# A transformer layer on eight cores: skewed layer-norm tiles, and activation loads issued one block earlier

### Which function is being tuned?

```python
x = _layernorm(x + attention(x))          # local window + 64 pooled latents, gated
def ffn(xf):                              # xf: (S, 1024)
    sg = xf @ shared_gate_w.T             # (S, 2048)
    su = xf @ shared_up_w.T
    shared_out = silu(sg) * su @ shared_down_w.T
    topk_idx, w, _ = _route(xf, router_w, correction_bias)   # 4 of 16 experts
    combine = zeros((S, E)).at[arange(S)[:, None], topk_idx].add(w)
    g = einsum('sc,ech->esh', xf, gate_w) # all 16 experts, h = 256
    u = einsum('sc,ech->esh', xf, up_w)
    hw = silu(g) * u * combine.T[:, :, None]
    return shared_out + einsum('esh,ehc->sc', hw, down_w)
x = _layernorm(x + ffn(x))
```

### Which lines change?

In `phase15` the loop body is cut into five steps: L1 (load, statistics), L2 (logarithm and exponential for the reciprocal deviation), L3 (the negative scaled mean), L4 (normalise, cast, store f32), L5 (transpose, stage, store bf16, router logits). Round i emits L1 of tile i, L2 of tile i-1, L3 of i-2, L4 of i-3, L5 of i-4. The small statistics tiles get four buffers, the cast tile two; `y1stage` keeps one. In `phase2` and `phase3` the load of block tb+1's `y1s` is issued at the top of block tb; in `phase3` a buffer's reuse now waits for the matmuls that read it.

```diff
-        bnst = S("bnst", [128, 12], F32)
-        mv = S("mv", [128, 2], F32)
+        bnst = S("bnst", [128, 4, 12], F32)
+        mv = S("mv", [128, 4, 2], F32)
...
-        y1bf = S("y1bf", [128, 1024], BF16)
+        y1bf = S("y1bf", [128, 2, 1024], BF16)
...
+        for i in range(16 + 4):
+            if i < 16:
+                L1(i)
+            if 0 <= i - 1 < 16:
+                L2(i - 1)
+            if 0 <= i - 2 < 16:
+                L3(i - 2)
+            if 0 <= i - 3 < 16:
+                L4(i - 3)
+            if 0 <= i - 4 < 16:
+                L5(i - 4)
...
-        for tb in range(8):
+        def emit_y1s_load(tb):
             sl = tb % 2
             w = list(self.tk_yfsp_all)
             if y1s_rel[sl] is not None:
                 w.append(y1s_rel[sl])
-            ldy_a = st_y1s.dma(P, "sy", y1s[:, sl, 0:4, :],
...
+            a = st_y1s.dma(P, "sy", y1s[:, sl, 0:4, :],
...
+        ldy_toks = {0: emit_y1s_load(0)}
+        for tb in range(8):
+            sl = tb % 2
+            ldy_a, ldy_b = ldy_toks[tb]
+            if tb + 1 < 8:
+                ldy_toks[tb + 1] = emit_y1s_load(tb + 1)
...
+        ldy3_toks = {0: emit_y1s3_load(0)}
+        for tb in range(8):
+            sl = tb % 2
+            ldy = ldy3_toks[tb]
+            if tb + 1 < 8:
+                ldy3_toks[tb + 1] = emit_y1s3_load(tb + 1)
...
                 rot_u.release(slu, ve, ve.n)
+            y1s_rel[sl] = (pe, pe.n)
```

More of the change, by code:

```diff
@@ L1041, in phase15 @@
         y0r = S("y0r", [128, 4, 1024], F32)
-        bnst = S("bnst", [128, 12], F32)
-        mv = S("mv", [128, 2], F32)
-        lnv = S("lnv", [128, 1], F32)
-        rstd = S("rstd", [128, 1], F32)
-        nmr = S("nmr", [128, 1], F32)
+        bnst = S("bnst", [128, 4, 12], F32)
+        mv = S("mv", [128, 4, 2], F32)
+        lnv = S("lnv", [128, 4], F32)
+        rstd = S("rstd", [128, 4], F32)
+        nmr = S("nmr", [128, 4], F32)
         y1f = S("y1f", [128, 4, 1024], F32)
-        y1bf = S("y1bf", [128, 1024], BF16)
+        y1bf = S("y1bf", [128, 2, 1024], BF16)
         y1stage = S("y1stage", [128, 2, 4, 128], BF16)
@@ L1080, in phase15, with L1 @@
         st_y1fmsp = self.new_stream("yfsp", 4)
-        for t in range(16):
+        vmv_a = [0] * 16
+        vrs_a = [0] * 16
+        vnm_a = [0] * 16
+        vy1b_a = [0] * 16
+        mv_rel = [None] * 4
+        nmr_rel = [None] * 4
+        y1bf_rel = [None, None]
+        def L1(t):
             sl = t % 4
@@ L1090, in phase15 @@
                               d["y0_sp"][t][:, 512:1024], waits=w)
-            P.op("ve", lambda e, sl=sl: e.bn_stats(out=bnst[:, 0:6],
+            P.op("ve", lambda e, sl=sl: e.bn_stats(out=bnst[:, sl, 0:6],
                                                    in_=y0r[:, sl, 0:512]),
                  waits=[ldt0])
-            P.op("ve", lambda e, sl=sl: e.bn_stats(out=bnst[:, 6:12],
+            P.op("ve", lambda e, sl=sl: e.bn_stats(out=bnst[:, sl, 6:12],
                                                    in_=y0r[:, sl, 512:1024]),
@@ L1097, in phase15 @@
             P.drain("ve")
[L1098 to L1102, removed]
-            P.drain("se")
-            P.op("se", lambda e: e.activation(out=rstd[:], in_=lnv[:],
-                                              func=AF.Exp, scale=-0.5), inc=se)
@@ L1106, in phase15 @@
[L1106 to L1117, removed]
+            wagg = [mv_rel[sl]] if mv_rel[sl] is not None else []
@@ new lines, in L1, with L2 @@
+            P.op("ve", lambda e, sl=sl: e.bn_aggr(out=mv[:, sl, :],
+                                                  in_=bnst[:, sl, :]),
+                 waits=wagg, inc=ve)
+            vmv_a[t] = ve.n
+        def L2(t):
+            sl = t % 4
+            P.op("se", lambda e, sl=sl: e.activation(
+                out=lnv[:, sl:sl + 1], in_=mv[:, sl, 1:2],
+                func=AF.Ln, bias=self.epsv[:, 0:1]),
+                waits=[(ve, vmv_a[t]), self.tk_eps])
+            P.drain("se")
+            P.op("se", lambda e, sl=sl: e.activation(
+                out=rstd[:, sl:sl + 1], in_=lnv[:, sl:sl + 1],
+                func=AF.Exp, scale=-0.5), inc=se)
+            vrs_a[t] = se.n
+            mv_rel[sl] = (se, se.n)
@@ new lines, in L3, with L4 @@
+        def L3(t):
+            sl = t % 4
+            w = [(se, vrs_a[t])]
+            if nmr_rel[sl] is not None:
+                w.append(nmr_rel[sl])
+            P.op("ve", lambda e, sl=sl: e.tensor_scalar(
+                out=nmr[:, sl:sl + 1], in0=mv[:, sl, 0:1],
+                scalar1=rstd[:, sl:sl + 1], scalar2=-1.0,
+                op0=OP.mult, op1=OP.mult), waits=w, inc=ve)
+            vnm_a[t] = ve.n
+        def L4(t):
+            sl = t % 4
+            sb2 = t % 2
+            wy1 = [(ve, vnm_a[t])]
+            if y1f_rel[sl] is not None:
+                wy1 += y1f_rel[sl]
+            P.op("se", lambda e, sl=sl: e.activation(
+                out=y1f[:, sl, :], in_=y0r[:, sl, :], func=AF.Identity,
+                scale=rstd[:, sl:sl + 1], bias=nmr[:, sl:sl + 1]),
+                waits=wy1, inc=se)
@@ L1118, in phase15 @@
             y0r_rel[sl] = (se, se.n)
+            nmr_rel[sl] = (se, se.n)
             P.drain("se")
-            P.op("se", lambda e, sly=sly: e.copy(out=y1bf[:], in_=y1f[:, sly, :]),
-                 inc=se)
-            vy1b = se.n
+            wbf = [y1bf_rel[sb2]] if y1bf_rel[sb2] is not None else []
+            P.op("se", lambda e, sl=sl, sb2=sb2: e.copy(
+                out=y1bf[:, sb2, :], in_=y1f[:, sl, :]), waits=wbf, inc=se)
+            vy1b_a[t] = se.n
             tks0 = st_y1sp.dma(P, "sy", d["y1_sp"][t][:, 0:512],
-                               y1f[:, sly, 0:512], waits=[(se, vy1b)])
+                               y1f[:, sl, 0:512], waits=[(se, vy1b_a[t])])
@@ L1125, in phase15, with L5 @@
             tks1 = st_y1sp.dma(P, "sy", d["y1_sp"][t][:, 512:1024],
-                               y1f[:, sly, 512:1024], waits=[(se, vy1b)])
-            y1f_rel[sly] = [tks0, tks1]
+                               y1f[:, sl, 512:1024], waits=[(se, vy1b_a[t])])
+            y1f_rel[sl] = [tks0, tks1]
+        def L5(t):
+            sb2 = t % 2
             yst_w = [(s, s.n) for s in st_y1fmsp.sems] if t > 0 else []
             if self.p15_mode < 1:
-                continue
+                return
@@ L1131, in phase15 @@
             for g2 in range(2):
                 slot, w2 = rot_bt2.acquire()
-                w2 = list(w2) + [(se, vy1b)] + yst_w
+                w2 = list(w2) + [(se, vy1b_a[t])] + yst_w
                 for i in range(4):
                     fc = g2 * 4 + i
[L1136 to L1139, removed]
+                    P.op("te", lambda e, sl2=slot, i=i, fc=fc, sb2=sb2:
+                         e.transpose(
+                             ps_bt[sl2][:, i * 128:(i + 1) * 128],
+                             y1bf[:, sb2, fc * 128:(fc + 1) * 128],
+                             self.ident[:]),
+                         waits=w2 if i == 0 else (), inc=pe if i == 3 else None)
@@ L1145, in phase15 @@
                 rot_bt2.release(slot, se, se.n)
+            y1bf_rel[sb2] = (pe, pe.n)
             vstage = se.n
@@ L1361, in phase2 @@
                 w.append(y1s_rel[sl])
-            ldy_a = st_y1s.dma(P, "sy", y1s[:, sl, 0:4, :],
[L1363 to L1367, removed]
+            a = st_y1s.dma(P, "sy", y1s[:, sl, 0:4, :],
+                           d["y1fm_sp"][:, 0:4, tb * 256:(tb + 1) * 256],
+                           waits=w)
+            b = st_y1s.dma(P, "sy", y1s[:, sl, 4:8, :],
+                           d["y1fm_sp"][:, 4:8, tb * 256:(tb + 1) * 256],
+                           waits=w)
+            return [a, b]
+        ldy_toks = {0: emit_y1s_load(0)}
[4 more added lines that the diff above has]
+                ldy_toks[tb + 1] = emit_y1s_load(tb + 1)
             hw_ve = [0] * 16
@@ L1554, in phase3, with emit_y1s3_load @@
         h_prev3 = [0, 0]
-        for tb in range(8):
+        def emit_y1s3_load(tb):
             sl = tb % 2
@@ L1560, in phase3 @@
                 w.append(y1s_rel[sl])
[L1561 to L1567, removed]
+            a = st_y1s3.dma(P, "sy", y1s[:, sl, 0:4, :],
+                            d["y1fm_sp"][:, 0:4, tb * 256:(tb + 1) * 256],
+                            waits=w)
+            b = st_y1s3.dma(P, "sy", y1s[:, sl, 4:8, :],
+                            d["y1fm_sp"][:, 4:8, tb * 256:(tb + 1) * 256],
+                            waits=w)
+            return [a, b]
+        ldy3_toks = {0: emit_y1s3_load(0)}
[4 more added lines that the diff above has]
+                ldy3_toks[tb + 1] = emit_y1s3_load(tb + 1)
             h_ve = [0] * 16
```

### Where does the old version spend its time?

One profiled execution on the slowest core, in us unless ns is written; L12 is line 12 of the kernel. 1 busy time (PEld: TensorE's weight loads), 2 busy tenths in 40 slices (PEclk: granted clock), 3 DMA queues, 4 the chain that ended last, 5 costly groups with the idle time before them and its releaser, 6 DMA issues. The chain is left out here.

```text
span 2862.9 us, 33464 instructions; the slowest of 8 cores (2835.9 to 2862.9 us)
## 1 busy us (share of the span) xinstructions
PE 1721.8 (60%) x11368; PEld 1057.1 (37%) x11368; DVE 820.9 (29%) x2083; ACT 645.3 (23%) x1693; POOL 201.9 (7%) x329
## 2 busy tenths in 40 slices
PE   0858586764434450001129779789779756677776
PEld 0424232332111110000017557557557534455554
DVE  0172736456443440001132222222222211122122
ACT  0264645545222110013311001001001001122121
POOL 1000000000011111100000000000000000000000
PEclk9968687776666665555559899889889878888898
DMA  9643444334977875653335555555555653211112
GB/s 166 100 75 54 74 74 74 60 52 91 151 171 182 176 148 138 134 130 107 102 118 181 191 184 177 184 184 176 185 183 170 199 178 123 81 52 52 52 66 75
DMA packets 185652, 363.15 MB, mean 127 GB/s; under 512 B 30272, under 2 KB 89984, under 8 KB 183952
## 3 DMA queue, kind: packets, MB, share of 16 engines
q0 software_dynamic: 94048, 182.90, 30.2%
q1 hardware_dynamic: 91440, 178.11, 19.0%
HBM read 367.69 MB, written 79.69 MB: 156 GB/s over the span
## 5 line engine op out<-in xcount | busy, mean ns | idle before, releaser
L1397 PE MATMUL ps_g<-y1s,gw_sb 128*128 128x256 bf16 x2048 | 259.0, 282 | 118.1 <-DMA y1s<-y1fm_sp 118.1
L1397 PEld LDWEIGHTS ps_g<-y1s,gw_sb 128*128 128x128 bf16 x2048 | 195.8, 101 | 160.1 <-issue 119.5
L1452 DVE TENSOR_TENSOR h_sb<-sg_sb,ps_u 128x512 bf16<-128x512 bf16 x128 | 88.0, 687 | 581.8 <-PE ps_u L1410 581.8
L1410 PE MATMUL ps_u<-y1s,uwb 128*128 128x256 bf16 x2048 | 250.4, 277 | 0.0
L1448 ACT ACTIVATE sg_sb<-ps_g 128x512 bf16<-128x512 f32 x128 | 76.4, 597 | 752.5 <-PE ps_g L1397 752.5
L1433 PE MATMUL ps_rt<-dwb,hwst 128*128 128x512 bf16 x1024 | 241.9, 379 | 1.2 <-DVE hwst L1462 0.5
L1573 PE MATMUL ps_g<-y1s,sgw 128*128 128x256 bf16 x1024 | 143.9, 287 | 159.9 <-DMA y1s<-y1fm_sp 159.9
L1136 PE MATMUL ps_b<-ident,y1bf 128*128 128x128 bf16 x128 | 16.2, 306 | 361.1 <-ACT y1bf L1120 361.1
L1410 PEld LDWEIGHTS ps_u<-y1s,uwb 128*128 128x128 bf16 x2048 | 203.7, 100 | 27.4 <-issue 0.8
L1573 PEld LDWEIGHTS ps_g<-y1s,sgw 128*128 128x128 bf16 x1024 | 104.6, 103 | 180.0 <-issue 163.6
L1136 PEld LDWEIGHTS ps_b<-ident,y1bf 128*128 128x128 bf16 x128 | 12.4, 137 | 362.5 <-issue 362.5
(11 more groups left out here) (181 smaller groups left out, 2089.4 us busy)
## 6 DMA issues: line engine op xcount, KB each, us to landing
dwb<-dwbf_sp POOLq DMA_DIRECT2D x128, 512.0 KB, 3.7
uwb<-uwbf_sp SPq DMA_DIRECT2D x128, 512.0 KB, 3.6
ring<-x_all POOLq DMA_DIRECT2D x64, 512.0 KB, 8.9
xres<-x_own SPq DMA_DIRECT2D x16, 512.0 KB, 14.5
gw_sb<-gate_w POOLq DMA_DIRECT2D x4, 2048.0 KB, 35.7
stg<-down_w POOLq DMA_DIRECT2D x16, 512.0 KB, 7.7
y_sp<-y0b SPq DMA_DIRECT2D x16, 512.0 KB, 5.6
dwbf_sp<-stg POOLq DMA_DIRECT2D x16, 512.0 KB, 3.2
```

The lines of the kernel that those rows point to most:

```text
L1397: e.matmul(ps_g[:, mh * 256:(mh + 1) * 256], self.gw_sb[:, e_i, cc, mh * 128:(mh + 1) * 128], y1s[:, sl, cc, :], start=(cc == 0), stop=(cc ...
L1410: e.matmul(ps_u[:, mh * 256:(mh + 1) * 256], uwb[:, su, cc, mh * 128:(mh + 1) * 128], y1s[:, sl, cc, :], start=(cc == 0), stop=(cc == 7)),
L1452: P.op("ve", lambda e, sgsl=sgsl: e.tensor_tensor(out=h_sb[:], in0=sg_sb[:, sgsl, :], in1=ps_u[:], op=OP.mult), waits=[(se, silu_prev), (p ...
```

### What were the times without the change?

| what | value |
|---|---|
| median of 2 runs | 2880.19 us (2872.04 to 2888.34) |
| the profiled execution | 2864.49 us, span 2862.9 us on the slowest core |
| TensorE busy, VectorE busy, ScalarE busy | 60%, 29%, 23% of the span |
| `phase15`: first y0r issue, first and last transposes | 1257.7, 1268.8, 1454.6 us |
| ScalarE work of one `phase15` tile (L1100 to L1165) | 4.0 us |
| `phase2`: first gate matmuls, last up matmuls | 1490.6, 2325.2 us |
| `phase3`: first gate matmuls, last up matmuls | 2382.0, 2834.9 us |
| idle of TensorE before L1397 and before L1573, ended by the load of y1s | 118.1 us (8 times), 159.9 us (8 times) |
| issue to landing of y1s loads, median | 4.0 us |
| issue to landing of 512 KB y_sp<-y0b stores, uwb loads | 5.6 us, 3.6 us |

### Faster or slower?

The edit saved 5.0% of the run time.

The changed kernel takes 2735.98 us (median of 13 runs) against 2872.43 us for the kernel before (10 runs); the ratio is 0.9497, with a 95% interval of 0.9461 to 0.9533. Of 2872 us that is some 144 us less. The ratio leaves out the runs in a slower state of the chip (of the changed kernel those of 2796.70, 2813.85 and 2881.99 us), so it is not quite that of the two medians, which lie 136 us apart.

The account below looks back on a forecast made before the run. The prediction took TensorE to wait for data, not for its own work. Layer norm minus 53 us, routed stage minus 14 and shared stage minus 45 summed to 112 of 2880, so 2768 us, 8 times in 10 between 2725 and 2818.

Parts of the forecast that it names:

- Faster, 2768 us, range 2725 to 2818: Whole kernel: 112 us less of 2880, so 2768 us; range 8 times in 10; faster by over 2% with 0.87.
- Layer norm, 53 us forecast: Layer-norm stage: the skew overlaps loads, statistics and ScalarE's work, so 198 us becomes about 145.
- 8 us a tile: Layer-norm stage: serial store, landing, transposes and copies of the single staging buffer, estimated from landings of 3 to 6 us.
- four filling rounds: Layer-norm stage: four short rounds to fill the skewed loop, counted in the about 145 us.
- Routed stage, 14 us forecast: Routed block boundaries: up matmuls start near 1598 instead of 1600.31, counted as 2 us at each of 7 boundaries.
- land some 4 us later: Routed block boundary: first up-projection weights, still issued behind the stores at 1593.71, land some 4 us after that.
- Shared stage, 45 us forecast: Shared block boundaries: TensorE goes on at once until PSUM is full; about 6.5 us at each of 7 boundaries.
- The way to no gain: Layer norm stays near 12 us a tile, expert stages' clock falls a few per cent: 2865 us; within 2%, 0.11.

### Why was the prediction right, and where its terms were off?

The main cause of the gain is that SyncE issues loads and stores in one order, and a load issued behind a store that waits for its data cannot start before that data exists. In the layer norm the next tile's load stood behind the stores of the tile before it. With nothing but the loads issued three tiles earlier, in the old loop, tiles came 6.24 us apart instead of 12.4 and the kernel took 0.9674 of its time before (2785.12 us); the skewed loop alone took 0.9662 (2780.38 us). The whole change took 0.9497 (2735.98 against 2872.43 us), and the rest of it is the same cause in the shared stage: with the skew kept and the routed stage put back to the old order of loads, so that of the early loads only those of the shared stage were left, it took 0.9494.

- **Faster, 2768 us, range 2725 to 2818: right in direction, and 2736 lies in the range.** The forecast gain was 112 us, the measured one some 144. That the time fell inside the range is in part luck, because two errors have opposite signs: the layer norm gained 49 us more than forecast, the routed stage 17 us less. With the layer norm sized right and the other terms as they were, the sum would have been 2719 us, below the range.
- **Layer norm, 53 us forecast: the overlap was right, its size was not.** The forecast took the single staging buffer (store, landing, transposes, copies) for what stays serial, at 8 us a tile, and added four filling rounds. The step that failed was "8 us a tile". It took the landing of a staging store from 3 to 6 us, the latter that of 512 KB transfers. The staging stores, of 128 KB each, landed in a median 2.8 us, and tiles are 5.8 us apart instead of 12.4. The charge for four filling rounds failed too: the first transposes come 12.3 us after the first load's issue, against 11.2 before; the loads of the first four tiles are issued within 4.1 us. That the staging buffer alone stays serial is not shown: the transposes waited 48.6 us for it over 15 tiles, but ScalarE also waited 11.7 us for statistics, whose loads are still issued behind the staging stores. The stage became 101.9 us shorter, from 232.9 to 131.0 us on core 0.
- **Routed stage, 14 us forecast: wrong.** The forecast had the activations ready in SBUF and the pause at a block boundary end 2 us sooner, with the first up-projection weights. The step that failed was that the first up-projection weights "land some 4 us later" and the up matmuls start some 2 us sooner. The weights took 6.3 us from issue to use (1504.42 to 1510.77), and in the kernel before, where the up matmuls started 6.6 us after the issue of the first weights, this wait lay hidden behind that for the activations, but barely: with the routed stage put back, TensorE once waited 0.4 us for weights too. Which load ended the pause changed, not its length: on core 0, 118.1 us of waiting for activations became 5.1 us of it and 112.3 us of waiting for weights, and with this part alone undone the kernel took 0.9494 of the time before, against 0.9497. That the weights' place behind the stores is what kept the pause was shown by issuing three of them ahead of the stores: 2665.11 us, the stage 762.0 us instead of 837.2. What the forecast did not ask is why the last store came so late: VectorE's sum for it waited 7.49 us for a load issued behind the block's first store, and with the weights moved this wait stands, by the order of the rows, behind what is left of the pause (4.7 us a boundary); moving that load was not tried.
- **Shared stage, 45 us forecast: right, 44.7 us in the trace and 48 us between two runs that differ in it alone.** The terms hold one by one: four groups run at once, TensorE then waits for ScalarE's output tile and its first SiLU (8.34 us at the first boundary), and the groups behind the wait start cold, at the lower clock level (granted clock 0.50). ScalarE had finished the first output tile at 2336.5 and stood idle until 2344.4, while a gate group in PSUM was ready for it, because the second tile's logarithm came first in its program. That logarithm waited for VectorE, which had waited 6.25 us for a load issued behind the store of the first output tile: the cause of the gain is also what limits it. The Trainium skill ("TensorE: Matmul & The Clock Gate", "Architectural detail: the array is 16× 32×32, not 1× 128×128") calls ScalarE's queue strictly first in, first out; these rows agree.
- **The way to no gain did not come.** The forecast's rival was that the staging stores queue, so that layer-norm tiles stay near 12 us apart, and that the granted clock falls as the pauses go. Tiles came 5.8 us apart. The granted clock was 0.92 before and 0.93 after in the routed stage, whose pauses stayed, and went from 0.87 to 0.91 in the shared one, whose pauses got shorter; with three weight loads moved as well it was 0.97 in the routed stage.

What stays open: whether a second staging buffer would bring the skewed tiles below 5.8 us. The transposes' wait ends with the staging store (48.6 us over 15 tiles), but ScalarE has 4.0 us of work in each tile, so by the 5.8 and the 4.0 us at most 1.8 us a tile could be gained (an estimate). Nor were the skew and loads issued further ahead tried together, or the two loads that still stand behind a store at the boundaries of the expert stages.

### What carries over to other kernels?

Where one engine issues loads and stores, look at each stall for the store that stands ahead of the load, and issue the load before it; here that alone brought nearly all that reordering the computation did (6.24 us a tile by early loads alone, 5.8 by the full skew, 12.4 before). Before moving one load, list all loads that stand behind the same store and find the one that lands last among those the consumer needs: moving only the activations, with the weights left behind, gained nothing here, and three weight loads moved gained 75 us of stage time more. Then ask what that store itself waits for: here it was again a load behind an earlier store. The Trainium skill ("DMA: Bandwidth & Descriptors", "Rules for kernel authors") says to issue a DMA early and to wait on its semaphore late; the runs agree for the layer norm and the shared stage, and in the routed stage it had to hold for every operand at once.

### What did the runs show of the hardware that was not expected?

At a restart behind a pause, the first 512 KB weight load took 6.3 us from issue to use, against a median of 4.3 us for all such loads of that run: it is issued 1.4 us behind two activation loads, with other weight loads following it. Whether these are what makes it slow was not tried.

The granted clock did not fall as TensorE got busier. In a stretch of 50 us of the routed stage of the changed kernel, counted from the start of each core's span, with TensorE over 99% busy, it was at its upper level, 2.4 GHz, on all eight cores; cores 0 and 7 (stretch, length, busy time and instructions of TensorE's matmuls, its weight loads, VectorE, ScalarE and GpSimd, granted clock, DMA share, GB/s):

```profile
1520.00:1570.00 50.00, 50.00 (x371) 35.40 (x370) 12.37 (x18) 5.38 (x9) 4.78 (x9) 1.00 0.58 189
...
1520.00:1570.00 50.00, 50.00 (x374) 35.48 (x372) 12.38 (x18) 5.37 (x9) 4.75 (x9) 1.00 0.58 190
```

The Trainium skill ("TensorE: Matmul & The Clock Gate", "Seeing it yourself") gives 13/16 of the clock once three cores of a die run dense matmuls, measured on its default power profile; these rows do not agree. Which power profile they ran on is not on record.
